# A graph network kernel: the last update in halves, bias rows as one product, and other small moves

## The diff under test

The bias rows of a step are added by one wide product that opens the accumulation (the row's columns repeated for each tile of 128) in place of one product per tile behind each weight product. In layers 1 and 2 the root product stands behind the last gathered rows of its step, and ScalarE copies it after the sums in place of before them. In layer 2 the products for the table come first and have a semaphore of their own, src_made, on which the copy to the table's stage waits. `make_further` makes its hot rows with one two-step comparison from the base and the line, in place of an addition to a scratch column, a semaphore, and a comparison. VectorE's loop of layer 0 gets a fixed slot in a block of instructions. The last block's update goes through its four steps in two halves, of 512 and of 384 nodes, with semaphores h_* of their own; the output is stored in two transfers.

```diff
--- before.py
+++ after.py
...
@@ -347,11 +357,12 @@
         APART_AT = (0, 2, 4, 6, 9, 11)
         LIT_AT = (1, 3, 5, 7, 10, 12)
 
-        ROOT_AT = 44
 
         def rel_slot(s, i):
 
             return i if s.near else i + PH
+
+        HEAD = 150
 
         LEAD = 2
         LAST = Step(3 * NBK - 1, 3 * NBK - 1)
@@ -361,7 +372,8 @@
                 a, b = l * NBK + 2, (l + 1) * NBK - 1
                 for g in (a - 2, a - 1):
                     do(Step(g, g))
-                with nc.Fori(0, (b - a) // 2, engines=[eng.engine], hint_back_edge=True) as i:
+                placed_at = {eng.engine: HEAD} if l == 0 and eng.engine == nc.vector.engine else None
+                with nc.Fori(0, (b - a) // 2, engines=[eng.engine], hint_back_edge=True, head_slot=placed_at) as i:
                     for d in range(2):
                         do(Step(i * 2 + (a + d), a + 2 + d))
                 do(Step(b, b))
@@ -866,6 +878,12 @@
             def halves_of(s):
                 return [slice(h * P, (h + 1) * P) for h in range(s.w // P)]
 
+            def bias_of(s, to, name):
+
+                n = s.w // P
+                mm(to[:, 0:s.w].rearrange("p (h f) -> p h f", f=P), row_sum[:, :],
+                   R[name].rearrange("p (a f) -> p a f", a=1).broadcast_to([P, n, P]), True, False)
+
             def take_root(s):
 
                 l = s.layer
@@ -873,9 +891,9 @@
                 pe.wait_ge(split, s.g + LEAD)
                 if l == 2:
                     pe.wait_ge(up_kept, s.u + 1)
+                bias_of(s, ps_root, f"wl_b{l}")
                 for c in halves_of(s):
-                    mm(ps_root[:, c], xin[s.par][:, c], M[f"wr{l}"], True, False)
-                    last = mm(ps_root[:, c], row_sum[:, :], R[f"wl_b{l}"], False, True)
+                    last = mm(ps_root[:, c], xin[s.par][:, c], M[f"wr{l}"], False, True)
                 last.then_inc(root_made, 1)
 
             def project(s):
@@ -896,17 +914,19 @@
             def feed(s):
 
                 l = s.layer
-                pe.wait_ge(feat_made, s.g + 1)
-                for h in range(s.w // P):
-                    c = slice(h * P, (h + 1) * P)
-                    if l < 2:
-                        mm(ps_lin[:, c], feat[:, c], M[f"lin{l + 1}"], True, False)
-                        last = mm(ps_lin[:, c], row_sum[:, :], R[f"lin_b{l + 1}"], False, True)
-                    else:
-                        mm(ps_lin[:, c], feat[:, c], M["m_src"], True, True)
-                        mm(ps_proj[:, c], feat[:, c], M["m_dst"], True, False)
-                        mm(ps_proj[:, c], row_sum[:, :], R["m_b1"], False, True)
-                if l == 2:
+                if l < 2:
+                    bias_of(s, ps_lin, f"lin_b{l + 1}")
+                    pe.wait_ge(feat_made, s.g + 1)
+                    for c in halves_of(s):
+                        last = mm(ps_lin[:, c], feat[:, c], M[f"lin{l + 1}"], False, True)
+                else:
+                    pe.wait_ge(feat_made, s.g + 1)
+                    for c in halves_of(s):
+                        last = mm(ps_lin[:, c], feat[:, c], M["m_src"], True, True)
+                    last.then_inc(src_made, 1)
+                    bias_of(s, ps_proj, "m_b1")
+                    for c in halves_of(s):
+                        mm(ps_proj[:, c], feat[:, c], M["m_dst"], False, True)
                     last = mm(ps_up[:, 0:s.w], M["u_x"], feat[:, 0:s.w], True, True)
                 last.then_inc(lin_made, 1)
 
@@ -948,16 +968,15 @@
                         pieces = {3: project, 29: flip, 38: feed} if s.first else {2: project, 22: flip, 30: feed}
                         if t in pieces:
                             pieces[t](s.prev)
-                        if not s.first and t == ROOT_AT:
-                            take_root(s)
+
                         if s.near and t % 7 == 6 and t > 7:
                             sum_near(s, t // 7 - 1)
-                    if s.first:
-                        take_root(s)
                     if s.near:
                         sum_near(s, GN - 1)
                 if s.near:
                     sum_more(s)
+                if not s.makes:
+                    take_root(s)
                 if s.layer == 0:
                     sum_degrees(s, ring[:, s.par, NT, :])
                 if s.like == NBK:
@@ -997,7 +1016,6 @@
                     last.then_inc(e_summed, 1)
                     pe.reg_add(visit, visit, 1)
 
-            HALF = [(0, 512), (512, BW)]
 
             pe.wait_ge(averaged, LAST.ended(LEAD))
             pe.wait_ge(split, LAST.ended(LEAD))
@@ -1048,6 +1066,19 @@
                                                 agg[:, bass.ds(b * BW + a, c - a)], start=True, stop=True)
                     last.then_inc(u_proj if step == 1 else u_prod, 1)
 
+            def half_product(b, n, step, h):
+                a, c = HALF[h]
+                if step == 3:
+                    pe.wait_ge(h_relu, n * 2 + (h + 1))
+                    for t in range(a // P, c // P):
+                        last = nc.tensor.matmul(ps_u[step][:, t * P:(t + 1) * P], urelu_b[:, t * P:(t + 1) * P],
+                                                M["u_w2"], start=True, stop=True)
+                    last.then_inc(h_out, 1)
+                else:
+                    pe.wait_ge(h_mean if step == 1 else h_agg, n * 2 + (h + 1))
+                    nc.tensor.matmul(ps_u[step][:, a:c], M["m_w2" if step == 1 else "u_agg"], half(agg, b, h),
+                                     start=True, stop=True).then_inc(h_proj if step == 1 else h_prod, 1)
+
             def message_group(m, s, earlier=True, update=True):
                 if earlier:
                     edge_sum(m - 2, s)
@@ -1075,9 +1106,13 @@
                 sum_visits(w.of(RING - 2 + s), lambda k: msg[s % 2][:, k * P:(k + 1) * P],
                            m_relu, NG - 2 + s + 1 + RING)
             pe.wait_ge(m_sum, NG + 2)
+            pe.reg_mov(visit, 0)
             with pe.Fori(w.at_block(), NB) as b:
-                for step_ in (1, 2, 3):
-                    update_product(b, step_)
+                n = pe.snap(visit, min_val=0, max_val=NB)
+                for step in (1, 2, 3):
+                    for h in range(2):
+                        half_product(b, n, step, h)
+                pe.reg_add(visit, visit, 1)
 
         @block.scalar
         def _(act):
@@ -1187,13 +1222,15 @@
                     nc.scalar.activation(feat[:, 0:s.w], ps_turn[:, 0:s.w], ACT.Relu).then_inc(feat_made, 1)
 
             def first_part(s):
-                act.wait_ge(lin_made, s.g + 1)
                 part = dsts(tab[(s.layer + 1) % 2][:, 0, :], s)
                 if s.layer < 2:
+                    act.wait_ge(lin_made, s.g + 1)
                     nc.scalar.activation(part, ps_lin[:, 0:s.w], ACT.Relu).then_inc(part_made, 1)
                 else:
+                    act.wait_ge(src_made, s.u + 1)
                     act.wait_ge(tab_out, (s.u + 1) * 16)
                     nc.scalar.activation(stage[:, 0:s.w], ps_lin[:, 0:s.w], ACT.Copy).then_inc(staged, 1)
+                    act.wait_ge(lin_made, s.g + 1)
                     nc.scalar.activation(part, ps_proj[:, 0:s.w], ACT.Copy).then_inc(part_made, 1)
                     act.wait_ge(own_out, (s.u + 1) * 16)
                     nc.scalar.activation(upk[:, 0:s.w], ps_up[:, 0:s.w], ACT.Copy).then_inc(up_kept, 1)
@@ -1215,11 +1252,8 @@
                         if s.prev and i in after:
                             after[i](s.prev)
                 elif s.prev:
-                    if not s.prev.makes:
-                        keep_root(s.prev)
                     collect(s.prev)
-                    if s.prev.makes:
-                        keep_root(s.prev)
+                    keep_root(s.prev)
                     spread(s.prev)
                     features(s.prev)
                     first_part(s.prev)
@@ -1236,8 +1270,8 @@
                 keep_pair(Step(0, 0), i, None)
                 place_pair(Step(1, 1), i)
             run_steps(act, steps_of)
+            collect(LAST)
             keep_root(LAST)
-            collect(LAST)
             spread(LAST)
             features(LAST)
             first_part(LAST)
@@ -1287,10 +1321,24 @@
                 w.load(j)
                 for s in range(RING):
                     message_group(j * RING + s, s)
+            turn = act.alloc_register("act_turn")
+            act.reg_mov(turn, 0)
             with act.Fori(w.at_block(), NB) as b:
-                update_load(b)
-                update_relu(b)
-                update_store(b)
+                n = act.snap(turn, min_val=0, max_val=NB)
+                act.wait_ge(h_agg, n * 2 + 2)
+                act.sem_inc(passed, 1)
+                act.dma_start(tiles(blk(cnt, b)), dram_blk(x1_dram, b)).then_inc(x1_in, 16)
+                for h, (a, c) in enumerate(HALF):
+                    act.wait_ge(h_sum, n * 2 + (h + 1))
```

(54 more changed lines are left out.)

## The computation

```
h = relu(layernorm(x))
for i in 0..2:                                 # first network
    xp  = relu(h @ lin_w[i].T + lin_b[i])
    agg = segment_sum(xp[src], dst) / max(count, 1)
    h   = agg @ linl_w[i].T + linl_b[i] + h @ linr_w[i].T
    if i < 2: h = layernorm(relu(h)) * g[i] + b[i]
x = x + h
h = relu(layernorm(x))                         # second network
m = relu(h[src] @ W_src + h[dst] @ W_dst + edge_attr @ W_edge + msg_b1) @ msg_w2 + msg_b2
agg = segment_sum(m, dst) / max(count, 1)
x = x + relu(h @ U_x + agg @ U_agg + upd_b1) @ upd_w2 + upd_b2
```

## Baseline

| what | value |
|---|---|
| time, median of 3 runs (range) | 2676.76 us (2673.3 to 2677.34) |
| the profiled execution: time, span | 2665.71 us, 2663.9 us |
| busy: TensorE products, VectorE, ScalarE, GpSimd | 2262.5, 1476.4, 650.7, 1655.7 us |
| mean granted TensorE clock | 0.946 of full speed |

### One profiled run, no edit

How to read it: one execution, slowest core, us unless ns; L and a number is a source line. 1 busy time by engine, 2 the same in 40 slices (tenths; PEclk the granted TensorE clock), 3 DMA queues, 4 the chain that set the end, 5 groups by cost and what they waited for, 6 DMA issues and landing times.

```text
span 2663.9 us, 71939 instructions
## 1 busy us (share of the span) xinstructions
PE 2262.5 (85%) x21578; PEld 1965.6 (74%) x21579; DVE 1476.4 (55%) x4745; ACT 650.7 (24%) x1307; POOL 1655.7 (62%) x1776
## 2 busy tenths in 40 slices
PE   2698988898898999998999987888887878788786
PEld 2466766676677898887988977777777767777685
DVE  8778777787753333333343334545555645545554
ACT  1356666676540111111111120101111110101110
POOL 2124443444436777757777747777777777777774
PEclk9799999999999999999999998998999999899998
DMA  4424434534456777776777756555554555555552
GB/s 133 124 95 153 165 110 152 167 109 156 141 162 235 246 251 254 253 235 229 261 252 245 250 190 219 161 164 161 163 177 147 171 162 166 160 168 163 161 168 76
DMA packets 253825, 476.53 MB, mean 179 GB/s; under 512 B 126845, under 2 KB 191755, under 8 KB 247146
## 3 DMA queue, kind: packets, MB, share of 16 engines
q1 hardware_dynamic: 172506, 325.70, 35.6%
q0 software_dynamic: 68400, 142.83, 19.5%
q10 hardware_dynamic: 12768, 6.42, 0.8%
HBM read 384.85 MB, written 89.95 MB: 178 GB/s over the span
## 4 chain that ended last, share of the span: by engine, by line
PE 39%; POOL 14%; issue 14%; DVE 13%; DMA 11%; DVEq 5%; ACT 1%; SPq 0%; ACTq 0%; POOLq 0%
PE ps_h L705 20%; POOL rows_g L680 11%; DMA rows_g<-table,idx 4%; DMA own<-parts_dram,idxg 4%; PE ps_t L705 3%; PE ps_h L995 3%; POOL own L630 3%; PE ps_x L1023 3%; DMA idx<-src_c 3%; DVE own L1490 2%; DVE own L1478 2%; PE ps_x L705 2%; PE ps_b L1023 2%; DVEq L413 1%; PE ps_b L705 1%
## 5 line engine op out<-in xcount | busy, mean ns | idle before, releaser
L630 POOL DMA_INDIRECT own<-parts_dram,idxg x816 | 786.2, 963 | 584.4 <-PE ps_h L705 316.8
L680 POOL DMA_INDIRECT rows_g<-table,idx x832 | 787.1, 946 | 279.3 <-issue 271.6
L705 PE MATMUL ps_h<-ring,tab 128*128 128x256 bf16 (+2 forms) x7497 | 919.2, 272 | 10.2 <-issue 7.3
L705 PEld LDWEIGHTS ps_h<-ring,tab 128*128 128x128 bf16 (+1 forms) x7497 | 714.0, 99 | 136.5 <-issue 22.5
L995 PE MATMUL ps_h<-onehot,tab 128*128 x2432 | 322.4, 293 | 79.5 <-issue 60.9
L995 PEld LDWEIGHTS ps_h<-onehot,tab 128*128 128x128 f32 x2432 | 303.6, 205 | 85.8 <-issue 84.5
L1249 ACT ACTIVATE tab<-rows_g 128x1024 f32<-128x1024 f32 x104 | 109.9, 1057 | 927.4 <-DVE rows_g L1754 904.4
L1490 DVE TENSOR_SCALAR own<-iota,rows_g 128x392 bf16<-128x392 f16 x792 | 214.5, 326 | 66.1 <-issue 40.0
L1743 DVE SCALAR_TENSOR_TENSOR tab<-tab,con,ps_t 128x1024 int32 x152 | 189.7, 1274 | 37.1 <-issue 37.1
L705 PE MATMUL ps_h<-onehot,own 128*128 128x128 bf16 x2448 | 189.1, 219 | 24.6 <-DMA own<-parts_dram,idxg 24.2
L1727 DVE SCALAR_TENSOR_TENSOR onehot<-ps_t,con,dst_f 128x1024 f32 x152 | 194.4, 1279 | 3.7 <-issue 3.1
(11 more groups left out here) (205 smaller groups left out, 2566.8 us busy)
## 6 DMA issues: line engine op xcount, KB each, us to landing
ring<-adj_dram SPq DMA_DIRECT2D x32, 3136.0 KB
tab<-edge_t SPq DMA_DIRECT2D x104, 512.0 KB
tab<-dst_g SPq DMA_DIRECT2D x104, 512.0 KB
adj_dram<-ring SPq DMA_DIRECT2D x16, 3136.0 KB, 10.9
rows_g<-table,idx POOLq DMA_INDIRECT x832
own<-parts_dram,idxg POOLq DMA_INDIRECT x816
small<-xt_dram SPq DMA_DIRECT2D x48, 192.0 KB, 3.7
parts_dram<-tab SPq DMA_DIRECT2D x96, 96.0 KB
```

Source lines behind the costliest of these rows:

```text
L630: pool.indirect_dma_start(rows3[:, s.slot(i), :], None, parts_dram[s.layer % 2], bass.IndirectOffsetOnAxis(ap=idxg[:, s.odd, i:i + 1], axi ...
L680: pool.indirect_dma_start(rows_g[:, s, k, :], None, table, bass.IndirectOffsetOnAxis(ap=idx[:, s, k:k + 1], axis=0),).then_inc(gathered[s] ...
L705: return nc.tensor.matmul(at, lhs, rhs, start=start, stop=stop, skip_group_check=True)
```

## A guess before measuring

TensorE was taken to bound layers 1 and 2, TensorE with VectorE layer 0, GpSimd's gathers the edge groups. Terms of 27.5 us, taken as 25 us for overlap, off 2676.8 us gave 2652 us, 2638 to 2667 us.

## On the chip

Run time went down by 1.2%.

The changed kernel takes 2642.71 us (median of 4 runs, 2639.41 to 2645.27) against 2675.78 us before (4 runs), 33.1 us less. The ratio is 0.9879, with a 95% interval of 0.9864 to 0.9893. The profiled executions differ by less, 2643.32 us against 2665.71 us, because the profiled run of before lies 10 us under its median. The traces therefore show 22.4 us of the gain, and the rest can't be placed in a stretch.

A forecast was written before the change was run, and what follows sets the result against it.

The forecast's parts named there:

- the root product: Layer 1: the 0.9 us root leaves the loop from last gathered rows to a gather; TensorE's idle time bounds this: 6 us.
- VectorE's part: Layer 0: 92 additions leave VectorE, about 21 us with handshakes; a third to a half on the path: 8 us.
- The fixed slot of VectorE's loop: VectorE's loop in layer 0: moving it waits for instructions either way; nothing counted.
- The wide bias product: Bias rows: one product saves two loads, about 0.1 us twice a step in 48 steps, some 8 us; 6 count.
- The table's product first: Chain into the edge groups: six product records are enough instead of 15, so the gathers start 3 us earlier.
- The last update in halves: Last block's update: engines overlap on two halves, 15.0 us falls to 10.5 us: 4.5 us less.

## Review

### Why the prediction was right

The forecast was 2652 us, 2638 to 2667 us, faster with a chance of 0.88; the time was 2642.7 us. The way and the range were right, and the terms less so than the sum: the root product was counted at 6 us and brought none where it was expected, while VectorE's part was counted at 8 us and brought 13.5 us in layer 0 alone. That these two cancel is luck.

**Main cause: VectorE's loop in layer 0.** Layer 0 ended 13.8 us sooner. The new comparison for further chunks (one instruction in place of an addition, a semaphore and a comparison), put alone into the kernel before, is enough for that: it took 19.7 us off the time, where the whole change takes 33.1 us (2651.55 us, ratio 0.993). Layer 0 ended 13.5 us sooner with it (782.2 against 795.7 us), as it does in the changed kernel (781.9 us). The prediction gave this term 8 us, "a third to a half" of 21 us of removed work. Both of its figures were off. Only some 13 us of VectorE's busy time left in the whole kernel, because the two-step comparison takes 323 ns where the one-step one took 258 ns. And nearly as much as that came off the time of layer 0, with the help of instruction waits: in twelve looped steps VectorE's busy time fell by 9.5 us, its two largest waits for instructions by 9.4 us, and the steps by 10.3 us. How the 10.3 us divide between the two isn't settled. The comparison isn't needed for the gain either: with the old one put back and the fixed slot of the loop kept, the changed kernel took 2643.2 us and ended layer 0 at 783.7 us, as fast as with the new one. Either part is enough, and no run leaves out both. Not settled either is where the other 6 of the 19.7 us lie: its own profiled run was 16.8 us shorter than that of before, 13.5 us of it in layer 0.

**The fixed slot of VectorE's loop** was counted as nothing, "either way". By itself, in the kernel before, it was worth 10.4 us (2660.82 us, ratio 0.9968): VectorE's two largest waits for instructions in the twelve steps fell from 61.1 to 45.8 us with the same work. The steps got 16.2 us shorter, and waits of 5.6 us ahead of them and of 5.2 us in the first step of layer 2 took part of it back. In the changed kernel it bought nothing: without it the time was 2634.55 us, with layer 0 at 781.1 us. Instruction memory is what such a wait points to.
**The root product behind the gathered rows** was the term that failed: predicted 6 us, measured none in layer 1, where it was expected. Layer 1's last 14 steps took 22.58 us each before and 22.57 us after. Busy times of these steps in the changed kernel (window, length, TensorE, its weight loads, VectorE, ScalarE, GpSimd, granted clock, DMA share, GB/s), and what GpSimd waited for:

```profile
851.83:1167.76 315.93, 307.32 (x3140) 278.95 (x3139) 118.20 (x525) 32.65 (x70) 238.75 (x264) 1.00 0.75 245
```

```profile
POOL own L642 <- issue: 61.7, 203, 0.3
POOL own L642 <- PE ps_h L717: 5.2, 17, 0.3
POOL onehot L653 <- issue: 4.3, 14, 0.3
```

GpSimd's busy time looks like 75%, but no gap before a gather is longer than 0.3 us. It starts a gather every 1.25 us, 18 in a step, 22.5 us, and that is the step. TensorE's work fell by 3.2 us in these steps (310.54 to 307.32 us) and it idled 3 us more. The chain of waits did go from TensorE's last rows to a gather, but such a link may be a wait of a few tenths; the prediction took the 9.38 us of transfer between the two for a loop that TensorE could shorten. Layer 2 is otherwise: TensorE is busy there for over 99%, gaps ahead of a gather reach 1.6 us, and its last 14 steps took 23.59 us each before and 23.29 us after, 4.2 us in all. Of these 1.5 us are the bias rows, by the run without them. The other 2.7 us belong to the places of the root product and of the table's products, which no run parts, and the first three steps of the layer lost 2 us again.

**The wide bias product** was predicted at 6 us. A root with its bias takes 0.83 us of TensorE (1562.29 to 1563.12) against 0.94 us before (1573.76 to 1574.70), the predicted 0.1 us a time; twice in 48 steps that is 9.6 us of TensorE, not "some 8". With one product per tile again the kernel took 2649.8 us, 7 us more, just clear of noise. Only 1.5 us of that is seen as steady time of layer 2's steps (23.40 against 23.29 us); where the others come from stays open.

**The table's product first** was predicted at 3 us. ScalarE's copy starts 1.69 us after the first product instead of 4.37 us, 2.7 us sooner, and the edge groups, paced by GpSimd at 1051 to 1052 us, hand this on whole. The gap that it is part of, from the end of layer 2 to the first gather, shrank by 4.4 us, from 17.0 to 12.6 us. Of the other 1.7 us, 1.6 us are one wait of VectorE for instructions that was there in the profile of before. In the two runs that add one VectorE part to the kernel before, that wait is missing and the gap is 15.9 us, so the table's part is some 3.2 us.

**The last update in halves** was predicted at 4.5 us and looked like 5.5 us in the two profiles. With the update in one piece and the rest of the change kept, the kernel took 2642.3 us, no more than the changed one, and its last update 15.6 us against 13.3 us. So at nearly the same clock the halves are worth 2.3 us, about 0.1%, less than the spread of the timed runs. The rest was TensorE's granted clock, 0.56 of full speed in that stretch of the profile of before, and 0.81 and 0.76 in the other two. The term had been worked out from product times at the low clock. In all eight profiles the update in one piece took 18.82, 18.30, 18.90 and 15.62 us (clocks 0.56, 0.64, 0.56, 0.81) and the update in halves 12.57 to 13.29 us (0.76 to 0.84); whether the halves help to keep the clock up isn't shown.

The single effects, 19.7 us for the comparison, 7 us for the bias rows, 2.7 us and 2.3 us, add up to 31.7 us, and the measured gain is 33.1 us. They come from runs with spreads of several us, leave out layer 2's 2.7 us and what the first steps of layer 1 lost (layer 1 took 3.0 us longer), and don't simply add: putting the old comparison back costs nothing where the slot is kept. So the agreement is no proof of each.

### What to carry to other kernels

Ask of every engine near a limit how far apart its instructions start, not how busy it is: 75% busy with a gap of 0.3 us behind each gather is a full engine, and work taken from another engine beside it brings nothing. Before crediting a change to the work that it removes, undo each part alone and also add it alone, since two parts that cure the same waits hide each other when only one is undone. After moving a loop in instruction memory, look for waits in the rest of that engine's program, too: 16.2 us won in the loop were 9.5 us at its layer's end. A gain read from one pair of profiles in a stretch where TensorE idles between short products needs the granted clock of both beside it.

### What the runs showed of the hardware that was not expected

- A comparison with two steps and two scalar columns on 128 f16 columns takes 323 ns, the one-step form 258 ns, in the profiles of after and before.
- The clock granted to TensorE in the last 13 to 19 us was 0.56, 0.81 and 0.76 of full speed in three profiles of kernels that differ little there, and 0.56, 0.64, 0.76, 0.76 and 0.84 in the other five. The levels are 1.2 and 2.4 GHz, so a mean in between is a time at either. The last update's three products at 0.56 took 3.2 us longer than at 0.81. Ahead of the last sums over edges TensorE had idled 7.34 us (clock 0.56), 6.60 us (0.81) and 6.20 us (0.76), and ahead of the update's first product 2.35, 2.34 and 2.05 us. The whole updates at 0.56 and 0.81 differ in the first of these by 0.74 us alone, so why the clock fell in one and not in the other stays open.
